# A Mamba and cross-attention phase: TensorE's order in its steps changed, and two elementwise operations moved from GpSimd to VectorE

## The edit

On TensorE, the second input projection moves in slot 3 from ahead of the attention heads to behind them. The convolution, two pieces of 16 matmuls at the ends of slot 3 and in slot 4, becomes four pieces of 8 in slots 3, 4, 4 and 5; each waits for both halves of the padded input. The projection of `u` (slot 9) moves behind the column sums of V and the turn of the log-sums, and the product of V with the negated mask moves from slot 12 to slot 11. The product with the SiLU factor (slot 0) and the sum with the output bias (slot 10) move from GpSimd to VectorE, behind the heads of their slots.

```diff
@@ -291,17 +291,16 @@
                     i.then_inc(S("in_proj"), 1)
                     k.free = free
 
-                def convolve(b, j):
+                def convolve(b, d):
                     pe.wait_ge(S("diag"), DT * TAPS)
-                    pe.wait_ge(S("in_pad"), 2 * b + j + 1)
+                    pe.wait_ge(S("in_pad"), 2 * b + 2)
                     pe.wait_ge(*ACC.free)
-                    for half in range(2):
-                        d = 2 * j + half
-                        for tap in range(TAPS):
-                            i = nc.tensor.matmul(ACC.t[:, half * T:(half + 1) * T], conv_diag[:, d, tap, :], xx_pad[:, d, tap:tap + T],
-                                                 start=tap == 0, stop=tap == TAPS - 1)
-                    i.then_inc(S("conv"), 1)
-                    ACC.free = S("conv_out"), 4 * b + 2 * j + 2
+                    for tap in range(TAPS):
+                        i = nc.tensor.matmul(ACC.t[:, d % 2 * T:(d % 2 + 1) * T], conv_diag[:, d, tap, :], xx_pad[:, d, tap:tap + T],
+                                             start=tap == 0, stop=tap == TAPS - 1)
+                    if d % 2:
+                        i.then_inc(S("conv"), 1)
+                        ACC.free = S("conv_out"), 4 * b + d + 1
 
                 def head_first(b, h):
                     k = HB[h % 2]
@@ -363,9 +362,6 @@
                                                  start=state == 0, stop=state == NS - 1)
                         i.then_inc(S("summed"), 1)
 
-                    if n == 3 and real(p):
-                        in_proj(p, 1, ACC, (S("in_pad"), 2 * p + 2))
-
 
                     if real(a_):
                         for h in (2 * n, 2 * n + 1):
@@ -384,19 +380,15 @@
 
                     if n == 2 and real(p):
                         in_proj(p, 0, ACC, (S("in_pad"), 2 * p + 1))
+                    if n == 3 and real(p):
+                        in_proj(p, 1, ACC, (S("in_pad"), 2 * p + 2))
+                        convolve(p, 0)
                     if n == 4 and real(p):
                         convolve(p, 1)
                     if n == 15 and real(p):
                         in_proj(p, 2, G, (S("res_in"), 2 * p + 1))
                     if n == 0 and real(it):
                         in_proj(it, 3, G, (S("res_in"), 2 * it + 2))
-                    if n == 9 and real(p):
-                        pe.wait_ge(S("u_silu"), p + 1)
-                        pe.wait_ge(*G.free)
-                        for d in range(DT):
-                            i = nc.tensor.matmul(G.t[0:2 * NS + RANK, 0:T], xproj[:, d, :], u[p % 2][:, d, :], start=d == 0, stop=d == DT - 1)
-                        i.then_inc(S("x_proj"), 1)
-                        G.free = S("bc"), 3 * p + 1
                     if n in (10, 11) and real(p):
                         j = n - 10
                         pe.wait_ge(S("low"), p + 1)
@@ -431,13 +423,15 @@
                             i = nc.tensor.matmul(G.t[:, 0:T], onesb[:, :], keepT[m % 2][:, c, :], start=c == 0, stop=c == TT - 1)
                         i.then_inc(S("kept_sum"), 1)
                         G.free = S("negated"), 3 * m + 1
-                    if n == 3 and real(p):
-                        convolve(p, 0)
                     if n == 4 and real(m):
                         pe.wait_ge(S("ln_a"), 8 * m + 8)
                         pe.wait_ge(*G.free)
                         turn(G, x1).then_inc(S("x1_turned"), 1)
                         G.free = S("x1T"), m + 1
+                    if n == 4 and real(p):
+                        convolve(p, 2)
+                    if n == 5 and real(p):
+                        convolve(p, 3)
                     if n == 5 and real(e):
                         pe.wait_ge(S("ln_c"), 8 * e + 8)
                         pe.wait_ge(*G.free)
@@ -460,16 +454,6 @@
                             i = nc.tensor.matmul(ACC.t[0:H, 0:D], ones16[:, :], V[:, c, :], start=c == 0, stop=c == TT - 1)
                         i.then_inc(S("v_cols"), 1)
                         ACC.free = S("cols"), m + 1
-                    if n == 12 and real(m):
-                        pe.wait_ge(S("negated"), 3 * m + 3)
-                        pe.wait_ge(S("v_added"), m + 1)
-                        pe.wait_ge(*G.free)
-                        for f in range(FT):
-                            for c in range(TT):
-                                i = nc.tensor.matmul(G.t[:, f * T:(f + 1) * T], V[:, c, f * P:(f + 1) * P], negT[:, c, :],
-                                                     start=c == 0, stop=c == TT - 1)
-                        i.then_inc(S("neg_v"), 1)
-                        G.free = S("v_neg"), m + 1
                     if n in (13, 14) and real(p):
                         k = n - 13
                         pe.wait_ge(S("less"), 2)
@@ -494,6 +478,23 @@
                             i = nc.tensor.transpose(k.t[0:H, q * P:(q + 1) * P], nlse[:, q, :], ident[:, :])
                         i.then_inc(S("lse_turned"), 1)
                         k.free = S("lseT"), a_ + 1
+                    if n == 9 and real(p):
+                        pe.wait_ge(S("u_silu"), p + 1)
+                        pe.wait_ge(*G.free)
+                        for d in range(DT):
+                            i = nc.tensor.matmul(G.t[0:2 * NS + RANK, 0:T], xproj[:, d, :], u[p % 2][:, d, :], start=d == 0, stop=d == DT - 1)
+                        i.then_inc(S("x_proj"), 1)
+                        G.free = S("bc"), 3 * p + 1
+                    if n == 11 and real(m):
+                        pe.wait_ge(S("negated"), 3 * m + 3)
+                        pe.wait_ge(S("v_added"), m + 1)
+                        pe.wait_ge(*G.free)
+                        for f in range(FT):
+                            for c in range(TT):
+                                i = nc.tensor.matmul(G.t[:, f * T:(f + 1) * T], V[:, c, f * P:(f + 1) * P], negT[:, c, :],
+                                                     start=c == 0, stop=c == TT - 1)
+                        i.then_inc(S("neg_v"), 1)
+                        G.free = S("v_neg"), m + 1
 
             def vector_program():
                 dve.wait_ge(S("raw_dma"), 16)
@@ -537,6 +538,11 @@
                                 nc.vector.tensor_tensor(probs[(16 * a_ + j) % 7][:, :, :], halves(HB[j % 2].t[:, :]), keepT[a_ % 2][:, :, :],
                                                         ALU.mult).then_inc(S("probs"), 1)
 
+                    if n == 0 and real(m):
+                        dve.wait_ge(S("y_taken"), 2 * m + 2)
+                        dve.wait_ge(S("gate_silu"), m + 1)
+                        w = work[m % 2][:, :, :]
+                        nc.vector.tensor_tensor(w, w, gate[m % 2][:, :, :], ALU.mult).then_inc(S("gated"), 1)
                     if n == 1 and real(e):
                         dve.wait_ge(S("values_lse"), 2 * e + 2)
                         dve.wait_ge(S("v_neg"), e + 1)
@@ -569,6 +575,13 @@
                         for c in range(TT):
                             nc.vector.scalar_tensor_tensor(negT[:, c, :], maskT[:, c, :], 0.0, any_kept[:, :], ALU.is_equal,
                                                            ALU.mult).then_inc(S("negated"), 1)
+                    if n == 10 and real(m):
+                        dve.wait_ge(S("ln_a"), 8 * m + 8)
+                        dve.wait_ge(S("x0_dma"), 144)
+                        dve.wait_ge(S(f"x2_store{m % 2}"), 16 * (m // 2))
+                        dve.wait_ge(S("x2_turned"), m - 1)
+                        nc.vector.tensor_tensor(x2[m % 2][:, :, :], x1[:, :, :], xw["bo"][:, :].unsqueeze(1).broadcast_to([P, TT, D]),
+                                                ALU.add).then_inc(S("biased"), 1)
                     if n == 8 and real(m):
                         dve.wait_ge(S("v_proj"), m + 1)
                         dve.wait_ge(S("v_cols"), m)
@@ -760,11 +773,6 @@
                         nc.gpsimd.tensor_tensor(hs[(g + 2) % 3][:, :, :], u[b % 2][:, :, :],
                                                 b_all[:, (g + 2) % 8, :].unsqueeze(1).broadcast_to([P, DT, T]),
                                                 ALU.mult).then_inc(S("dbu"), 1)
-                    if n == 0 and real(m):
-                        pool.wait_ge(S("y_taken"), 2 * m + 2)
-                        pool.wait_ge(S("gate_silu"), m + 1)
-                        w = work[m % 2][:, :, :]
-                        nc.gpsimd.tensor_tensor(w, w, gate[m % 2][:, :, :], ALU.mult).then_inc(S("gated"), 1)
                     if n == 2 and real(m):
                         ln_root("a", m, stats_a)
                     if n == 3 and real(e):
@@ -781,12 +789,6 @@
                         pool.wait_ge(S("k_rest"), 2 * m + s)
                         nc.gpsimd.tensor_tensor(k_proj[:, :, :] if s == 0 else k_parts[:, 2, :, :], k_proj[:, :, :], k_parts[:, s, :, :],
                                                 ALU.subtract).then_inc(S("k_rest"), 1)
```

(6 more changed lines are left out.)

## The computation

```python
# layer 0, per batch of 256 tokens (16 batches), D = 256; the rest of the layers is left out
def _L0_attn_ref(x, in_w, conv_w, conv_b, xproj_w, dt_w, dt_b, A_log, D, out_w):
    xr = x @ in_w.T
    xx, res = jnp.split(xr, 2, axis=-1)                 # 512 channels each
    xx = silu(causal_conv(xx.T, conv_w, taps=4) + conv_b)
    x_dbl = jnp.einsum('bdl,kd->blk', xx, xproj_w)
    delta, B, C = jnp.split(x_dbl, [16, 32], axis=-1)
    delta = jax.nn.softplus(delta @ dt_w.T + dt_b)
    y = selective_scan(xx, delta, -jnp.exp(A_log), B, C, D)   # 16 states
    y = y * jax.nn.silu(res.T)                          # the product with the SiLU factor
    return y.T @ out_w.T

def _L0_xattn_ref(query, key, value, mask, Wq, bq, Wk, bk, Wv, bv, Wo, bo):
    scores = q @ k.T / 4;  scores = where(mask == 0, -1e9, scores)   # 16 heads of 16
    p = log_softmax(scores)
    return (p @ v) @ Wo.T + bo                          # the sum with the output bias

x = _layernorm(x + _L0_attn_ref(x, ...))
x = _layernorm(x + _L0_xattn_ref(x, ctx_1024, ctx_1024, mask, ...))
...   # layer-0 mixture of experts, then attention, cross attention and experts of layer 1
```

## Baseline

| what | before |
|---|---|
| median of 3 runs | 3443.54 us |
| the profiled execution | 3443.89 us, span 3442.6 us |
| busy over the span | PE 80%, DVE 68%, ACT 53%, POOL 39% |
| one batch's 16 slots, from one scan of slot 15 to the next (802.62 to 901.49) | 98.87 us |
| busy in 800 to 899 us of it | PE 87.69, DVE 91.10, ACT 67.84, POOL 55.01 us |
| granted TensorE clock in 800 to 899 us | 0.93 |
| one scan (L514), median of 17 there | 2.284 us |
| sum with the output bias on POOL (L788) | 1.27 us for 128x512 |

### Profiler output for the unedited kernel

The page is one execution under the profiler, slowest core; times in us unless marked ns, Lnnn a source line. Parts: engine busy times, 40 slices in busy tenths (PEclk is TensorE's granted clock), DMA queues, the critical chain, the costliest instruction groups (busy, mean ns, idle before and its releaser), DMA issues.

```text
span 3442.6 us, 51316 instructions
## 1 busy us (share of the span) xinstructions
PE 2765.1 (80%) x17910; PEld 1891.1 (55%) x17910; DVE 2343.3 (68%) x3882; ACT 1838.6 (53%) x4306; POOL 1338.2 (39%) x833
## 2 busy tenths in 40 slices
PE   5788889889888898877679956888888888638980
PEld 3344555555555555544259934566666666527970
DVE  3999999999999999998455554445454545433336
ACT  3567767666676776665246444343444444313435
POOL 2565555555555555554004562112121212250006
PEclk8899999999999999989689968899999999868995
DMA  2033332223333322332224365244444444233224
GB/s 78 31 68 68 67 70 65 45 64 74 62 74 65 71 55 49 70 59 55 41 81 152 120 195 138 67 93 95 100 95 94 100 92 91 69 131 117 77 71 141
DMA packets 303744, 288.37 MB, mean 84 GB/s; under 512 B 78244, under 2 KB 274996, under 8 KB 300420
## 3 DMA queue, kind: packets, MB, share of 16 engines
q1 hardware_dynamic: 290534, 249.68, 30.9%
q0 software_dynamic: 12960, 35.41, 3.5%
HBM read 197.70 MB, written 87.29 MB: 83 GB/s over the span
## 4 chain that ended last, share of the span: by engine, by line
PE 43%; DVE 33%; issue 9%; ACT 7%; DMA 4%; POOL 3%; SPq 1%; DVEq 0%; POOLq 0%; ACTq 0%
DVE hs L514 13%; DVE nmaxC L532 4%; PE bank L362 4%; PE bank L184 3%; DVE probsC L537 2%; DVE hs L525 2%; DVE topX L1944 2%; PE bank L301 2%; PE bank L176 2%; PE bank L2345 2%; PE bank L2347 2%; PE bank L289 2%; PE bank L2346 2%; PE bank L1863 2%; PE bank L1752 1%
## 5 line engine op out<-in xcount | busy, mean ns | idle before, releaser
L760 POOL TENSOR_TENSOR hs<-u,b_all 128x1024 f32<-128x1024 f32 x256 | 607.4, 2373 | 565.7 <-DVE hs L514 349.7
L514 DVE TENSOR_TENSOR_SCAN hs<-dA,hs 128x1024 f32<-128x1024 f32 x256 | 671.1, 2621 | 6.7 <-ACT dA L610 3.8
L362 PE MATMUL bank<-hs,ident 128*128 128x512 f32 x1024 | 539.0, 652 | 2.0 <-DVE hs L525 2.0
L610 ACT ACTIVATE dA<-delta,w_A_log 128x255 f32<-128x255 f32 x1024 | 435.5, 506 | 31.2 <-DVE hs L514 30.4
L632 ACT ACTIVATE bank<-bank,nmaxC 128x256 f32<-128x256 f32 x512 | 227.9, 445 | 218.9 <-DVE nmaxC L532 218.5
L525 DVE TENSOR_TENSOR hs<-hs,bank 128x1024 f32<-128x1024 f32 x256 | 312.6, 1221 | 26.2 <-DVE hs L514 1.4
L362 PEld LDWEIGHTS bank<-hs,ident 128*128 128x128 f32 x1024 | 189.8, 206 | 155.5 <-issue 140.4
L532 DVE TENSOR_REDUCE nmaxC<-bank 128x2 f32<-128x512 f32 x256 | 165.3, 686 | 67.9 <-PE bank L315 67.9
L1944 DVE TENSOR_REDUCE topX<-bank 128x3 f32<-128x384 f32 x256 | 130.1, 552 | 80.9 <-PE bank L1723 80.7
L537 DVE TENSOR_TENSOR probsC<-bank,keepT 128x512 f32<-128x512 f32 x256 | 164.1, 683 | 14.1 <-PE bank L323 13.9
L2554 POOL DMA_INDIRECT w_raw<-sorted_y,y_index x64 | 62.8, 981 | 261.4 <-DMA sorted_y<-y_tile 242.3
(11 more groups left out here) (467 smaller groups left out, 7560.8 us busy)
## 6 DMA issues: line engine op xcount, KB each, us to landing
b_all<-scratch_b SPq DMA_DIRECT2D x64, 512.0 KB, 4.3
sorted_y<-y_tile SPq DMA_DIRECT2D x141, 128.0 KB, 1.7
scratch_q<-q_parts SPq DMA_DIRECT2D x96, 128.0 KB, 2.0
q_packed<-scratch_q SPq DMA_DIRECT2D x96, 128.0 KB, 5.1
scratch_q<-k_parts SPq DMA_DIRECT2D x96, 128.0 KB, 7.3
k_packed<-scratch_q SPq DMA_DIRECT2D x96, 128.0 KB, 5.3
joint<-scratch_q SPq DMA_DIRECT2D x32, 384.0 KB, 4.7
x_tile<-sorted_x SPq DMA_DIRECT2D x71, 128.0 KB, 2.1
```

The lines of the kernel that those rows point to most:

```text
L362: i = nc.tensor.matmul(Y[half].t[:, :], ident[:, :], flat(hs[(g - 1) % 3][:, 2 * half:2 * half + 2, :]), start=state == 0, stop=state == N ...
L514: nc.vector.tensor_tensor_scan(flat(h[:, :, :]), flat(dA[g % 2][:, :, :]), flat(h[:, :, :]), 0.0, ALU.mult, ALU.add).then_inc(S("scanned"), 1)
L610: i = nc.scalar.activation(dA[(g + 1) % 2][:, d, 1:], delta[b % 2][:, d, 1:], ACT.Exp, scale=A[:, d, (g + 1) % NS:(g + 1) % NS + 1])
L760: nc.gpsimd.tensor_tensor(hs[(g + 2) % 3][:, :, :], u[b % 2][:, :, :], b_all[:, (g + 2) % 8, :].unsqueeze(1).broadcast_to([P, DT, T]), ALU ...
```

## Forecast, written ahead of the run

VectorE was taken to bound the phase, busy 91.10 of 99 us a batch. Terms of 1.2 + 1.2 + 0.6 - 0.1 = 2.9 us, about 15 times, gave 43 us, so 3400 us, range 3376 to 3434.

## Timing with the edit

The kernel needs nearly the same time, 0.29% less.

With 20 runs on each side the kernel takes 3431.24 us (3417.78 to 3438.00) after the change and 3441.33 us (3424.44 to 3445.62) before it. The ratio is 0.9971, with a 95% interval of 0.9962 to 0.9980: 10 us faster, where 43 us were predicted. The prediction gave 0.17 to a time within 0.5%, which this is.

The account below looks back on a forecast made before the run.

Parts of the forecast that it names:

- the term for the column sums: Slot 9: with V's column sums ahead of the projection of u, VectorE's 2.3 us wait falls away; 1.2 us gain counted.
- The case against: Slots 3 to 5: late ScalarE exponentials lose 1 us each, VectorE carries 1.9 us more; about 3460 us; slower had 0.06.
- Slots 3 to 6: Heads first and half-size blocks: VectorE waits some 2 us less, part given back; 1.2 us gain counted.
- The product with the SiLU factor on VectorE: Slot 1's scan loses its delay of about 1.1 us, VectorE pays 1.22 us: a wash, -0.1 in the sum.
- The bias sum on VectorE: GpSimd's product starts earlier and delays the scan less: VectorE gains 1.3 us, pays about 0.7; 0.6 us gain.

## Looking back

### Why the prediction was wrong

The prediction forecast 3400 us, 43 us less than before, with a range of 3376 to 3434 us. The kernel took 3431.24 us against 3441.33 us before. The time lies inside the range, near its slow end; the direction was right, and the measured gain is a quarter of the forecast one. In what follows a batch passes through 16 slots, each from one scan to the next, and their times are means of the 12 batches with every stage filled.

**The main cause: TensorE's clock falls in a new wait in slot 9.** The change puts the projection of u behind the turn of the log-sums (two transposes into a score bank), and that turn needs a bank which VectorE has yet to read. TensorE idles 3.15 us there with a granted clock of 1.00 before it, and 0.60 in the 6.5 us after it. In these 6.5 us stand the projection (3.65 us in place of 1.93 us), the sum over the states (2.61 us in place of 1.88 us) and the scores, for which VectorE then waits. Slots 10 to 13 grow by 2.69 us a batch. The batches themselves show it: in seven of the 12 the clock in the 6.5 us from the projection on is 0.57 to 0.61 and slot 10 takes 7.65 to 7.86 us; in five it is 0.74, and slot 10 takes 6.6 us. When 8 matmuls without use were put into that wait, and order and dependences stayed, the clock stayed at 1.00, the kernel took 3396.9 us, and slots 10 to 13 came back to 23.58 us, against 26.20 with the change and 23.51 before. With the projection moved ahead of the turn the kernel took 3397.6 us. So this one effect is worth about 34 us, as much as the 33 us that were missing from the forecast; with four runs on the side of the filled wait the size is known to about 13 us, and the last scan of the phase started 35 us earlier in its trace.

This fits what the Trainium skill says in "TensorE: Matmul & The Clock Gate", under "What's actually happening": "the default state is throttled, and activity releases the throttle." By that rule the filled wait should keep the higher level, and the run with the fill agrees, with 1.00 in place of 0.60.

**The step that failed** is the term for the column sums, as the prediction put it: "With the sums ahead of it, VectorE's 2.3 us per batch fall away, but its next scan still needs the decay factors of ScalarE, so I count 1.2 us." The number of slot 9 was right: it became 1.31 us shorter. But the reckoning stopped at the end of that slot. It never followed TensorE, for which the same edit meant a later projection behind a longer wait, and it took that engine's durations as fixed. That cost 2.69 us a batch in slots 10 to 13, which the prediction put at nothing. The trace of before already held the hint, with the clock in the 5.3 us from the projection on and VectorE's wait for the column sums:

```profile
870.00:872.70 2.70, 0.10 (x1) 0.00 (x0) 2.56 (x4) 2.67 (x4) 2.29 (x1) 1.00 0.00 0
872.70:878.00 5.30, 5.25 (x17) 2.07 (x18) 2.96 (x6) 5.27 (x11) 3.77 (x3) 0.68 0.00 2
...
875.62 1.67 PE L460 MATMUL bank<-V,ones 128*16 128x256 f32 x4
...
877.33 0.41 DVE L580 TENSOR_TENSOR v_cols<-bank,w_head_block 16x256 f32<-16x256 f32 x1 [2.34 <-PE bank L460]
```

The projection took 2.94 us right after a wait of 2.65 us, and the sums 1.67 us; the same matmuls take 1.93 and 1.04 us with the clock held. So 1.64 of the 2.34 us that VectorE waited there were the slow clock, not the order. With all of the change but the projection left ahead of the sums, as before, the clock stayed at 1.00, VectorE waited 0.70 us, slot 9 took 6.52 us as with the change, and the kernel took 3398.8 us. The saving of slot 9 did not need the move to which the prediction put it down; that its size came out is in part luck.

**The case against.** It named ScalarE: score banks free later, and 1 us lost in each of slots 3 to 5. That did not come: slots 3 and 4 gained 3.06 us and slot 5 lost 0.56 us. Its 3460 us follow from its terms only if the gains of 1.3 and 1.1 us from the two operations moved to VectorE are counted in as well; without them the same terms (3 + 1.9 - 1.2 us a batch) give about 3499 us.

**Slots 3 to 6**, the heads ahead of the second input projection and the convolution in blocks of 8: forecast 1.2 us, measured 1.72 us a batch. Slots 3 and 4 gained 3.06 us, and slots 5 and 6, where the last blocks now stand, gave 1.34 us back. With TensorE's order alone it was 1.43 us, with the two moves to VectorE alone nothing was gained there, so the gain is the order's, as forecast; which of its two edits brings how much was not tried.

**The product with the SiLU factor on VectorE**: forecast a wash of 0.1 us loss, and beside TensorE's new order it is one. With that order and both operations left on GpSimd, slots 0 and 1 were already 0.54 us shorter; the full change has 0.63 us. With the two moves and TensorE's order left alone it was 0.58 us, so the two gains do not add. In the kernel with the filled wait it was only 0.22 us, since slot 0 is then 7.44 us; why was not tried.

**The bias sum on VectorE**: forecast a gain of 0.6 us, measured nothing. With it alone put back on GpSimd the kernel took 3430.8 us. What was expected of slot 12 did happen: its scan no longer waits out a GpSimd product. The kernel with the filled wait has slot 12 at 4.72 us, against 6.67 us before. But slots 10 and 11 are 1.04 and 0.99 us longer there: the sum takes 1.38 us, and a GpSimd subtraction now slips in ahead of the next scan and makes it 3.24 us. The forecast saw one meeting of the two engines go and not the one that came. With the two moves alone and TensorE's order as before, the sum took the forecast 0.68 us, but the same meeting came, and slots 10 to 12 were 0.26 us shorter in place of 0.6. Nor is the new meeting the sum's alone: with the change and the sum back on GpSimd, the scan of slot 11 still took 3.18 us.

**The size.** In the kernel with the filled wait a batch takes 95.5 us against 98.8 us before, that is 0.22 + 1.85 + 1.31 - 0.07 = 3.31 us less by slots, and the whole is 45 us faster than before. The prediction's 2.9 us a batch and 43 us are about what the change is worth with the clock held. That the sum is so near is luck: the bias sum brought 0.7 us less than its term, and slots 3 to 6 and slots 0 and 1 together 1.0 us more than theirs.

What stays open: how much the bias sum costs or gives once the clock is held was not tried by itself; neither was the product of V with the negated mask in slot 11. Slot 0 takes from 6.83 to 7.86 us with the change, and no experiment says why. Nor does one say why the clock held behind a wait of 2.34 us and fell behind one of 2.65 us before.

### What to carry to other kernels

When TensorE's instructions are reordered, ask of each one not only what waits for it, but what it now waits for, and look at the granted clock in the window behind each of its waits: a wait can cost the slow matmuls behind it on top of its length. Put the instruction whose input comes last behind those that others wait for, or fill the wait with matmuls that change nothing; here 8 of them, 1.7 us of TensorE's time, gave the kernel back 34 us. Before a delay is put down to the order of the work, look whether the work ahead of it ran at the lower clock. And a saving counts only when the next full period of the pipeline is shorter; a table of the step times, slot by slot, shows at once where it is given back.

### What the runs showed of the hardware

- One group of 8 matmuls (128x48 weights, 256 columns, f32) took 1.93 us with the clock held, 2.83 to 3.57 us before, and 3.02 to 3.65 us with the change. In a batch with 3.03 us the clock was 0.76 in the 7 us from there on, in one with 3.65 us it was 0.60 in 6.5 us, within one execution, with the same wait of 3.15 or 3.16 us ahead of both; slot 10 goes with it. A wait of TensorE of 2.34 us ahead of the group left the clock at 1.00 in one kernel and a wait of 2.65 us was followed by 0.68 in another; the work ahead of the wait differed too.
- GpSimd and VectorE hold each other up where VectorE reads two operands from SBUF: the scan of 2.28 us took 3.23 us when a GpSimd subtraction of 1.61 us had begun 0.51 us ahead of it, and 4.20 us when a GpSimd product of 2.36 us had begun 0.31 us ahead. A GpSimd subtraction of 1.6 us took 3.19 us when it began just behind a scan. A VectorE product with one operand in PSUM took 1.22 us beside a GpSimd product. The Trainium skill, in "SBUF — State Buffer", under "Terms", describes the shared port pair as held by one of the two for a whole instruction. The two scans agree with this: the rest of the GpSimd operation and 2.28 us make 3.38 and 4.33 us. The subtraction fits less well: it was done 0.95 us after the scan's end, where a wait for the whole scan and its own 1.6 us would be 0.65 us more.
- What was not expected is that taking a GpSimd operation away does not end the meetings: the scan of slot 12 fell from 4.20 to 2.28 us, and the scan of slot 11 rose to 3.24 us. It also rose, to 3.18 us, in TensorE's new order with the operation left on GpSimd.
